# Graph layers: the last 2,304 targets summed from gathered rows, the other 10,240 through a count matrix

## What was changed

- The edge stage counts only for 160 of the 196 units, in its first 160 steps. The counts are stored so that a chunk of a bank is one run per partition.
- A dense layer covers 10,240 targets through the count matrix: five groups as before and one of 448 + 448 + 384 targets.
- For the other 2,304 targets (18 tiles of 128), ScalarE's queue stores each group's part of the feature table in memory. POOL gathers the source rows of the last 74 half steps of edges (512 edges, 4 gathers of 128 rows of 256 bytes each). TensorE multiplies them, between the chunks and in the middle of them, by a one-hot matrix of 64 target columns, and VectorE adds each result to a window of `far_agg`.
- The own features of GCN and GIN layers are split in two f16 parts on VectorE and added to the sums by matmuls with an f16 identity. The transposes, their staging on POOL and the second output matmul are gone.
- The loops over groups in the dense stage are written out.

```diff
-A_BYTES = UNITS * P * TILES * UC
+UD = 160
+BLOCKS_OF_UNITS = -(-UD // BU)
 PARTS = [(0, 33), (33, 66), (66, 98)]
-CHUNKS = len(PARTS) * BANKS
+KP = PARTS[0][1]
+RUN = KP * UC
+A_BYTES = BLOCKS_OF_UNITS * P * len(PARTS) * BU * RUN
 SLOTS = 3
 XT = 7
@@ -60,7 +64,16 @@
...
+GATHER_FROM = UD * UC
+GATHER_TILES = TILES - GATHER_FROM // P
+HALF_0 = 317
+HALVES = -(-N_EDGES // EH) - HALF_0
+MARGIN = 64
+GATHER_COLS = MARGIN + GATHER_TILES * P + W
+ROW_SLOTS = 7
 LAYERS = 7
@@ -119,19 +132,21 @@
     irregular = nc.dram_tensor("irregular", (1, 1), I32, kind="Internal").ap()
...
+                def keep(block, u, t, q):
+                    sp.wait_ge(S["emptied"], taken_out(2 * t + q, UB - 1))
                     sp.sem_inc(S["passed"], 1)
-                    sp.dma_start(A_units[bass.ds(g, 1), :, :, :].rearrange("u p k c -> p (u k c)"), unit[q][:, :, :].rearrange("p k c -> p (k c)").bitcast(U8)).then_inc(S[f"kept{q}"], 16)
+                    sp.dma_start(A_units[bass.ds(block, 1), :, :, u, :].rearrange("b p s x -> (b p) s x"), unit[q][:, :, :].rearrange("p (s k) c -> p s (k c)", k=KP).bitcast(U8)).then_inc(S[f"kept{q}"], 16)
...
                 load(0, 0, 0)
                 load(1, 0, 1)
                 load(2, 1, 0)
-                with sp.Fori(0, STEPS - 1) as t:
-                    load(2 * t + 3, t + 1, 1)
-                    keep(t, 0)
-                    load(2 * t + 4, t + 2, 0)
-                    keep(t, 1)
+                with sp.Fori(0, UD // (2 * BU)) as pair:
+                    for i in range(2 * BU):
+                        t, q = BU * pair + i // 2, i % 2
+                        load_third(t, q)
+                        keep(2 * pair + i // BU, i % BU, t, q)
+                for g in range(UD // (2 * BU) * 2 * BU, UD):
+                    load_third(g // 2, g % 2)
+                    keep(g // BU, g % BU, g // 2, g % 2)
+                with sp.Fori(UD // 2, STEPS - 1) as t:
+                    load_third(t, 0)
+                    load_third(t, 1)
                 load(2 * STEPS + 1, STEPS, 1)
-                for q in range(2):
-                    keep(STEPS - 1, q)
                 for q in range(2):
...
+                with pe.Fori(0, UD // 2) as t:
+                    step(t, True)
+                with pe.Fori(UD // 2, STEPS) as t:
+                    step(t, False)
...
+DENSE = -(-GATHER_FROM // GC)
+WIDTHS = [[BC] * BANKS] * (DENSE - 1) + [[BC, BC, GATHER_FROM - (DENSE - 1) * GC - 2 * BC]]
...
+HALVES_AFTER = [[0] * 9 + [2] * 3] + [[0] * 3 + [1] * 4 + [2] * 5] * (DENSE - 2) + [[0] * 3 + [2] * 6]
+FOLD_TILES = 3
+FOLD_STEPS = GATHER_TILES // FOLD_TILES
+assert sum(sum(v) for v in HALVES_AFTER) == HALVES and HALVES % 2 == 0 and FOLD_STEPS == 6
...
+        own = sb("own", [P, 2 * GT, 2 * D], F16)
+        id16 = sb("id16", [P, P], F16)
+        to_window = sb("to_window", [P, HALVES * HT, W], F8)
+        rows = sb("rows", [P, ROW_SLOTS, HT, 2 * D], F16)
+        far_agg = sb("far_agg", [P, GATHER_COLS], F32)
...
+            def load(n, g):
+                banks = len(WIDTHS[g])
+                last = 2 * banks
+                for j in range(3 * banks):
+                    if j < SLOTS:
+                        sp.wait_ge(S["sums"], sums_before(n, g) + (j + 1 - SLOTS))
+                    elif j < last + SLOTS:
+                        sp.wait_ge(S["a_free"], frees_before(n, g) + (j + 1 - SLOTS))
+                    else:
+                        sp.wait_ge(S["sums"], sums_before(n, g) + (j + 1 - SLOTS - last))
+                    sp.sem_inc(S["passed"], 1)
+                    size = WIDTHS[g][j % banks] // UC * RUN
+                    block = A_units[BANKS * g + j % banks, :, j // banks, :, :].rearrange("p u x -> p (u x)")
+                    sp.dma_start(ring[:, j % SLOTS, 0:size], block[:, 0:size]).then_inc(a_in[j % SLOTS], 16)
...
+            def gather_halves(n):
+                pool.wait_ge(S["stored"], 16 * GROUPS * (n + 1))
+                for i in range(HALVES):
+                    s = i % ROW_SLOTS
+                    if i >= ROW_SLOTS:
+                        pool.wait_ge(S["stepped"], half_step(n, i - ROW_SLOTS) + 1)
+                    elif n:
+                        pool.wait_ge(S["stepped"], window_steps(n))
+                    pool.sem_inc(S["passed"], 1)
+                    for t in range(HT):
+                        at = HT * i + t
+                        pool.indirect_dma_start(rows[:, s, t, :], None, G["tables"][n % 2], bass.IndirectOffsetOnAxis(ap=T["gather_plan"][:, at:at + 1], axis=0)).then_inc(rows_in[s], 16)
...
+            def store_table(n, g):
+                if n < LAYERS:
+                    with act.If(flag < 1):
+                        act.wait_ge(S["input"], GROUPS * n + g + 1)
+                        act.sem_inc(S["passed"], 1)
+                        rows_of = G["tables"][n % 2].rearrange("(k p) d -> p k d", p=P)
+                        act.dma_start(rows_of[:, g * GT:(g + 1) * GT, :], table[n % 2][:, g * GT:(g + 1) * GT, :]).then_inc(S["stored"], 16)
+                    act.sem_inc(S["passed"], 1)
...
+            def take_far(n, at, to, width):
+                act.wait_ge(S["freed"], 2 + window_steps(n + 1))
+                nc.scalar.copy(agg[:, to:to + width], far_agg[:, at:at + width]).then_inc(S["agg_out"], 1)
...
+            def split_own(n, g):
+                v = h[:, at_group(g), :]
+                to = own[:, g // DENSE * GT:g // DENSE * GT + GT, :]
+                if KINDS[n] == GIN:
+                    ch(nc.vector.tensor_scalar(tmp[:, :, :], v, eps1[:, :], None, ALU.mult))
+                    v = tmp[:, :, :]
+                split(nc, ch, v, to, sq[:, :, :]).then_inc(S["own"], 1)
+                dve.wait_ge(S["own"], own_before(n, g) + 1)
+            def add_half(n, i):
+                step = half_step(n, i)
+                at = dve.value_load(T["gather_at"][0:1, i:i + 1], min_val=0, max_val=GATHER_COLS - W)
+                dve.wait_ge(S["stepped"], step + 1)
+                dve.wait_ge(S["freed"], 2 + step)
+                there = far_agg[:, bass.ds(at, W)]
+                nc.vector.tensor_tensor(there, there, ps_w[step % 2][:, 0:W], ALU.add).then_inc(S["freed"], 1)
...
+            def fold_bank(n, g, b, width):
+                if b == 0:
+                    pe.wait_ge(S["own"], own_before(n, g) + 1)
+                    pe.sem_inc(S["passed"], 1)
+                at = BC * b
+                while at < BC * b + width:
+                    t = at // P
+                    end = min((t + 1) * P, BC * b + width)
+                    mm(ps_a[:, b, at - BC * b:end - BC * b], own[:, g // DENSE * GT + t, :], id16[:, at - t * P:end - t * P], start=False, stop=False)
+                    at = end
+            def sum_half(n, i):
+                step, s = half_step(n, i), i % ROW_SLOTS
+                pe.wait_ge(S["windows"], i // 2 + 1)
+                pe.wait_ge(rows_in[s], 16 * HT * (rows_before(n, s) + i // ROW_SLOTS + 1))
+                pe.wait_ge(S["freed"], step + 1)
+                pe.sem_inc(S["passed"], 1)
+                for t in range(HT):
+                    last = mm(ps_w[step % 2][:, 0:W], rows[:, s, t, :], to_window[:, HT * i + t, :], start=(t == 0), stop=(t == HT - 1))
+                last.then_inc(S["stepped"], 1)
+            def fold_far(n, f):
+                step = fold_step(n, f)
+                if f == 0:
+                    pe.wait_ge(S["own"], own_before(n, DENSE) + 1)
+                pe.wait_ge(S["freed"], step + 1)
+                pe.sem_inc(S["passed"], 1)
+                for i in range(FOLD_TILES):
+                    t = GATHER_FROM // P - (DENSE - 1) * GT + f * FOLD_TILES + i
+                    last = mm(ps_w[step % 2][:, i * P:(i + 1) * P], own[:, t, :], id16[:, :], start=True, stop=True)
+                last.then_inc(S["stepped"], 1)
+            def blocks(n, g, chunks):
+                banks = len(WIDTHS[g])
                 for j in chunks:
-                    (k0, k1), b, s = PARTS[j // BANKS], j % BANKS, j % SLOTS
-                    pe.wait_ge(a_in[s], 16 * (CHUNKS // SLOTS * G_ + (j // SLOTS + 1)))
-                    if k0 == 0 and not (first and n == 0):
-                        pe.wait_ge(S["agg_out"], BANKS * G_ + (b + 1 - BANKS))
...
+                    (k0, k1), b, s = PARTS[j // banks], j % banks, j % SLOTS
+                    width = WIDTHS[g][b]
+                    pe.wait_ge(a_in[s], 16 * (loads_before(n, g) + j // SLOTS + 1))
+                    if k0 == 0 and g:
+                        pe.wait_ge(S["agg_out"], BANKS * (GROUPS * n + g - 1) + (b + 1))
+                    elif k0 == 0 and n:
+                        pe.wait_ge(S["agg_out"], BANKS * (GROUPS * (n - 1) + DENSE - 1) + (b + 1 if b < 3 else 0))
                     pe.sem_inc(S["passed"], 1)
+                    if n in FOLDING and k1 == TILES:
+                        fold_bank(n, g, b, width)
+                    far = list(halves_after(g, j))
```

(45 more changed lines are left out.)

## What the kernel has to compute

```python
edge_index = jnp.stack([src, dst])
h = jnp.maximum(_layernorm(x), 0.0)
x = x + _L0_gnn_ref(h, src, dst, edge_attr_8, ...)   # a message per edge, summed by target
h = jnp.maximum(_layernorm(x), 0.0)
x = x + _L1_gnn_ref(h, edge_index, W1, W2, W3)       # 3 GCN layers
h = jnp.maximum(_layernorm(x), 0.0)
x = x + _L2_gnn_ref(edge_index, h)                   # 3 light layers
h = jnp.maximum(_layernorm(x), 0.0)
x = x + _L3_gnn_ref(h, edge_index, eps, ...)         # 1 GIN layer
return x

def _gcn_layer(x, src, dst, W):
    deg_inv_sqrt = jax.lax.rsqrt(deg + 1.0)
    h = x * deg_inv_sqrt[:, None]
    agg = jax.ops.segment_sum(h[src], dst, num_segments=n)
    agg = (agg + x) * deg_inv_sqrt[:, None]
    return jax.nn.relu(agg @ W.T)

# a light layer: msgs = norm[:, None] * x[src]; x = segment_sum(msgs, dst)
# the GIN layer: agg = segment_sum(x[src], dst); h = (1.0 + eps) * x + agg
#                h = relu(h @ W1.T + b1) @ W2.T + b2
```

## The kernel as it stood

| | before |
|---|---|
| time, median of 3 runs | 8244.84 us (8231.84 to 8271.09) |
| profiled execution, its own time | 8260.11 us |
| its span in the trace | 8258.1 us |
| mean granted TensorE clock | 0.914 |
| TensorE matmul busy | 7458.7 us (90%) |
| VectorE, ScalarE, POOL busy | 3031.4, 2214.0, 1861.2 us |
| DMA | 1480.68 MB, mean 179 GB/s |
| edge stage, 1500 to 3000 us: TensorE busy, clock, DMA share | 1317.47 us of 1500, 0.87, 0.27 |
| first and last start of a count-matrix matmul | 4282.2 and 8228.6 us |

### One profiled run, no edit

How to read it: one execution, slowest core, us unless ns; L and a number is a source line. 1 busy time by engine, 2 the same in 40 slices (tenths; PEclk the granted TensorE clock), 3 DMA queues, 4 the chain that set the end, 5 groups by cost and what they waited for, 6 DMA issues and landing times. The chain is left out here.

```text
span 8258.1 us, 144107 instructions
## 1 busy us (share of the span) xinstructions
PE 7458.7 (90%) x45898; PEld 4988.5 (60%) x45898; DVE 3031.4 (37%) x5945; ACT 2214.0 (27%) x3688; POOL 1861.2 (23%) x1656
## 2 busy tenths in 40 slices
PE   1688888888888888888869999999999999999999
PEld 0367777776777777677755555555555555555554
DVE  5465666666666666566551000011110000111000
ACT  2444445555554555454410000000000000000000
POOL 2144445454444454444400000000000000000000
PEclk9587889898888898888879999999999999999999
DMA  4222222222222222222238787878788888888776
GB/s 127 72 86 82 83 84 96 87 95 88 89 89 83 90 93 90 82 89 87 82 107 281 271 281 268 280 271 281 268 287 293 289 290 295 290 290 295 265 272 224
DMA packets 759771, 1480.68 MB, mean 179 GB/s; under 512 B 117588, under 2 KB 148884, under 8 KB 759575
## 3 DMA queue, kind: packets, MB, share of 16 engines
q1 hardware_dynamic: 706376, 1370.45, 47.6%
q0 software_dynamic: 52352, 108.63, 4.9%
q10 hardware_dynamic: 946, 0.26, 0.0%
HBM read 1298.81 MB, written 180.32 MB: 179 GB/s over the span
## 5 line engine op out<-in xcount | busy, mean ns | idle before, releaser
L1357 PE MATMUL ps_a<-ring,table 128*128 128x448 fp8e4 x19208 | 3654.1, 353 | 44.4 <-DVE table L107 44.4
L1357 PEld LDWEIGHTS ps_a<-ring,table 128*128 128x128 f16 x19208 | 1881.3, 98 | 1793.3 <-DVE table L107 45.5
L663 POOL DMA_INDIRECT gathered<-u_source,plan x1576 | 1783.3, 1132 | 2175.4 <-PE ps_u L888 1555.6
L703 ACT CAST unit<-ps_c 128x490 fp8e4<-128x490 f32 (+1 forms) x2548 | 1651.3, 666 | 1820.6 <-PE ps_c L864 1320.2
L924 PEld LDWEIGHTS ps_m<-M_sb,z 128*128 128x128 f32 x9408 | 1407.8, 217 | 108.8 <-issue 14.8
L864 PE MATMUL ps_c<-cell_hot,lane_hot 128*128 128x490 f16 x2548 | 1048.7, 418 | 424.0 <-issue 410.3
L924 PE MATMUL ps_m<-M_sb,z 128*128 128x64 f32 x9408 | 1357.0, 294 | 0.0
L773 DVE TENSOR_TENSOR z<-ps_b,u 128x512 f32<-128x512 f32 x1184 | 809.9, 684 | 583.8 <-PE ps_b L897 315.2
L765 DVE TENSOR_SCALAR cell_hot<-iota_n,cell 128x490 f16<-128x490 f16 x2561 | 838.7, 354 | 417.1 <-PE ps_c L864 387.2
L1155 POOL COPY hst<-h 128x896 f32 x28 | 26.2, 936 | 3909.7 <-PE ps_t L1369 2460.7
L1181 ACT COPY agg<-ps_a 128x448 f32<-128x448 f32 x196 | 104.3, 532 | 2929.3 <-PE ps_a L1357 2929.3
(11 more groups left out here) (225 smaller groups left out, 3690.7 us busy)
## 6 DMA issues: line engine op xcount, KB each, us to landing
ring<-counts SPq DMA_DIRECT2D x392, 1848.0 KB, 7.2
ring<-counts SPq DMA_DIRECT2D x196, 1792.0 KB, 7.1
counts<-unit SPq DMA_DIRECT2D x196, 784.0 KB
dst_all<-dst_local SPq DMA_DIRECT2D x198, 256.0 KB
gathered<-u_source,plan POOLq DMA_INDIRECT x1576
window<-u_target SPq DMA_DIRECT2D x396, 32.0 KB
uv<-in_basisT SPq DMA_DIRECT2D x8, 792.0 KB, 5.2
basis<-basis_halves SPq DMA_DIRECT2D x198, 32.0 KB
```

Source lines behind the costliest of these rows:

```text
L663: pool.indirect_dma_start(gathered[q][:, i, :, :].rearrange("p s d -> p (s d)"), None, Us, bass.IndirectOffsetOnAxis(ap=T["plan"][:, at:at ...
L703: nc.scalar.copy(unit[q][:, :, BD * i:BD * i + n], got[:, :, 0:n], saturate=False).then_inc(S["emptied"], 1)
L1357: last = mm(ps_a[:, b, 0:BC].rearrange("p (u c) -> p u c", u=BU), table[n % 2][:, k, :], cells, start=(k == 0), stop=(k == TILES - 1))
```

## Forecast, written ahead of the run

The prediction took TensorE to bound both stages, dense and edge. From 8245 us it took 594 (dense) and 187 (edge) and added 20 for POOL, giving 7484 us; it predicted 7485 us, range 7390 to 7650.

## On the chip

The edit cost 7.8% of the run time.

| | before | after |
|---|---|---|
| time, median of 10 runs | 8272.71 us (8231.84 to 8317.94) | 8913.99 us (8867.51 to 8969.81) |
| ratio | | 1.0781, 95% interval 1.0749 to 1.0814 |
| span of the profiled execution | 8258.1 us | 8954.1 us |
| counting steps of the edge stage (first copy to last store) | 3770 us / 196 = 19.2 us | 3469 us / 160 = 21.7 us |
| first start of a count-matrix matmul | 4282.2 us | 4580.0 us |

Both stages are longer, the dense one by 387 us and the one ahead of it by 298 us, although the first does 18% less work in its count matrix and the second counts for 36 units less.

The account below looks back on a forecast made before the run.

Parts of the forecast that it names:

- a dense stage 574 us shorter: Dense stage: net 594 us less TensorE work over seven layers, with 20 us added back for POOL.
- POOL is nearly critical, and then it fits: Dense layers: 296 gathers take up to 450 us of POOL, starting 35 us into about 470 us of TensorE work.
- 20 us added for POOL: Dense stage: allowance of 20 us in the whole forecast for POOL being nearly critical while issuing the gathers.
- the better of the two figures that it gave: Dense layers: a gather costs 1.13 us plus 0.39 us of issue, or nearer 1.25 us with VectorE mostly idle.
- The way to a slower kernel that the prediction named: Dense layers: gathers over 1.9 us beside busy DMA; at 2.0 us the kernel takes about 8500 us; slower given 0.03.
- a cost of counting: Edge stage: counting holds TensorE 1,048.7 us and is preceded by 424.0 us of idle time, 7.5 us a unit.
- The saving in the edge stage: Edge stage: 36 of 196 units no longer counted, 5.2 us each, 187 us in all.
- The other terms: Dense stage: 667 us saved on target columns, 130 on transposes and own-feature matmuls; 28 for folding and 175 for new matmuls given back.
- the 25 us a layer: Dense layers: 296 matmuls of 64 columns with weight loads, 0.06 to 0.1 us each, 175 us over seven layers.
- No wait on DMA: Dense layers: DMA loses 18% of the counts, gains 38,000 rows of 256 bytes a layer; no wait expected.

## Looking back

### Why the prediction was wrong

**The main cause: POOL issues gathers in long unbroken runs, and in such a run the instructions of the other engines start late.** Of the 696 us between the two profiled executions 387 lie in the dense stage, which these runs of gathers explain, and 298 in the edge stage, whose cause is open in part. The prediction had a dense stage 574 us shorter; it became 387 us longer. With all but 4 of the 296 gathers of each layer taken out of the kernel after, its dense stage fell from 4334 to 3268 us, at a clock of 1.00: the gathers cost 1,066 us. Added to the kernel before, 42 at a time and with nobody waiting for them, they lengthened its dense stage from 3947 to 5858 us; the same number, 7 at a time with a rest of about 4 us, left it at 3950. In the kernel after, the harm lies in its 109 runs of 12 to 28 gathers. Some 640 us of idle time of TensorE end on "issue" (354 us of it ahead of count-matrix matmuls): 622 us of it within a run or in the 4 us behind one, and only 10 us of it within 10 us of the start of one. The other 426 of the 1,066 us are longer busy time, which goes with the clock: with such gaps it drops to its lower level of 1.2 GHz for part of the time, 0.88 on average over the dense stage instead of 1.00.

**The step that failed: "POOL is nearly critical, and then it fits", with 20 us added for POOL where 1,066 were lost.** The prediction asked whether POOL could issue 296 gathers in a layer, and that was right. A gather is issued every 1.25 us, the better of the two figures that it gave, and none of TensorE's waits in the dense stage was ended by the landing of a gathered row. It did not ask what POOL's issuing does to an engine that shares no data with it. The way to a slower kernel that the prediction named, a gather of more than 1.9 us, did not happen; the kernel was slower at 1.25 us.

**There was a sign in the trace of before.** Its edge stage has gathers too, 8 in a row, and 410.3 us of idle time before the counting matmuls that was put down to "issue", with a clock of 0.87. The prediction took this idle time for a cost of counting. With a rest after 4 gathers, and with all counting left in, the kernel before became 1.4% faster (8031.5 us beside 8202.37) and the clock in that stage rose from 0.83 to 0.95 on the same chip. So POOL's bursts do cost that stage time, through the clock. How much of the 410.3 us is POOL's is not shown: the rest took only 46 us of it away, and TensorE's idle time a step stayed at 2.4 us.

**The saving in the edge stage was mis-sized, and more than eaten up.** The prediction took 5.2 us for each of the 36 units that are no longer counted, 187 us. The 36 steps without counting took 16.6 us each (598 us) where a step took 19.2: 94 us saved, half of it. Most of these steps ran at a granted clock of 0.80 with a wait of about 1.7 us of TensorE inside POOL's burst, and took 17.0 us; the few at 1.00 took 13.2 to 14.1. The other 160 steps, whose work did not change, took 21.7 us instead of 19.2, 392 us more. The sum is the 298 us. It came again on a second chip (21.3 against 19.0 us a step), and hardly on a third, where the kernel before is slow as well (23.3 us in the two variants of the kernel after that ran there, against 23.0). Steps come in two kinds: in the kernel after, the 63 counting steps (of 153) whose longest wait of TensorE was under 1.2 us took 16.7 us on average at a clock of 0.99, the 70 with a wait of 2 us or more 25 to 27 us at 0.64 to 0.69. In the kernel before 12% of the steps took over 24 us, in the kernel after 42%. Which part of the change makes the long waits more frequent was not found, and this part of the outcome stays open. SyncE's loop of 14 steps, alone in the kernel before, made it 1.4% faster, and the store in three runs cost nothing (ratio 0.9975), but both were measured on chips where the stage is slow already, at 22 to 23 us a step. The placement of tiles and the code of the other engines were not tried.

**The other terms held.** Without the gathers the dense stage is 3268 us; the prediction's terms for it without the 20 us for POOL come to 3946 - 594 = 3352. They were even cautious: the four matmuls of a half step take 0.12 us (6833.61 to 6833.73 us), not the 0.34 us that the 25 us a layer stood for. Over 518 half steps that is some 114 us, more than the 84 us between the two. "No wait on DMA" held too, with a share of 0.66, since TensorE itself was late.

The Trainium skill, page "Runtime: NRT & Kernel Launch", section "Instruction fetch mechanics", says that instructions are streamed in blocks of 16 KiB ahead of use and that this is mostly hidden. The trace agrees: with 208 packets of 16,384 bytes of instructions instead of 66 and no gathers, TensorE was idle on "issue" for 14 us before count-matrix matmuls. The written-out loops were not the cause.

The Trainium skill, page "TensorE: Matmul & The Clock Gate", section "Architectural detail: the array is 16× 32×32, not 1× 128×128", gives TensorE a queue of 64 instructions and ScalarE and VectorE one of 8. That goes with what is seen in the edge stage, where ScalarE and VectorE are late first: in a burst that starts at 2014.8 us, ScalarE and VectorE start at 2020.7 and 2020.6 us on sums that TensorE had written by about 2018.3 and 2018.5, and only then, at 2021.6, does TensorE go on, which stood still from 2019.3. No run here shows these depths, and 64 instructions do not suffice for the 21.5 us, about 115 matmuls with as many weight loads, that TensorE ran on in a burst of 42 gathers. Why the hold-up begins when it does is open, and so is by which way POOL's gathers reach the others.

### What to carry to other kernels

An engine that issues gathers can slow engines with which it shares no semaphore: hold idle stretches that are put down to "issue" against the activity of POOL in time, and break long runs of gathers with a wait for the ones in flight (7 and a rest of 4 us cost TensorE nothing, where 42 in a row cost it 37 us in a group of 77). Before work is moved to gathers, run the gathers alone in the old kernel: that would have shown 1,900 us here.

### What the runs showed of the hardware that was not expected

- During a long run of gathers (128 rows of 256 bytes, one every 1.25 us) TensorE starts one matmul every 0.7 to 3.5 us, mostly 2.8, with nothing that it waits for, from 16 to 24 us into a run of 42 to 4 to 7 us past its end. In the kernel after it begins 11 to 16 us into a run.
- The number of gathers in flight is not it: at most 7 in both kernels, one with a dense stage of 5858 us, one with 3950.
- DMA at a share of 0.91 held up nothing while the gathers came in sevens.
- A break of 1.7 us after 4 gathers was enough: three such runs in a row went by without a late matmul.
- One and the same edge stage takes 19.0 to 19.2 us a step on two chips and 23.0 on another (the kernel before takes 8202, 8272 and 8971 us there), where the dense stage without gathers keeps its 3947 us.
